# Recurrent two-layer kernel: the LSTM cell state made by a scan of three terms a row, with f behind i and g

## The diff under test

The gates of a half no longer come in one tanh. i and g of a half come first, then f; each has its own signal. VectorE makes u = (1+i)g alone. The cell state is then one `tensor_tensor_scan` along a row: three terms for each column, state = factor * state + addend, with factors (0, tanh f, 1) and addends (c/2, c/2, u), so the state ends as c/2 (1 + tanh f) + u. The two copies of c/2 are written for both halves by one new instruction, `keep_c`, in place of two updates. The copies of input sums into PSUM are split in three: i and g; o0, f0 and o1 (one unused copy of a g1 block goes with them); and f1, which shares a bank with half 1's cell state and comes after `keep_c`. The copy with f0 and o stands ahead of half 1's h on VectorE. The turn of the first layer's sums always stands behind half 1's h, y of a step is made in the next step, and the transpose of `x_acc` stands at the end of the third step of a group instead of the start of the fourth. The lead of the first layer stays at eight steps.

```diff
@@ -9,20 +9,26 @@
 F = HALVES * LANES
 PHASES = LANES // BATCH
 GROUPS = T // PHASES
-HALF0, HALF1 = "ifg", "ifgoo"
-IFG = 3
-IFG0, IFG1, OUT0, OUT1 = range(4)
-BLOCKS = (IFG, IFG, 1, 1)
-FIRST = (0, IFG, 2 * IFG, 2 * IFG + 1)
-
-GATE_RUNS = ((0, 2, 0.5), (2, 3, 1.0), (3, 5, 0.5), (5, 6, 1.0), (6, 8, 0.5))
-G_BLOCKS = (2, 5)
+ORDER = ("i0", "g0", "i1", "g1", "o0", "f0", "o1", "f1")
+I, G, O, F_ = ([ORDER.index(f"{gate}{k}") for k in range(2)] for gate in "igof")
+
+PLACE = ((0, 0), (0, BATCH), (1, 0), (1, BATCH), (2, BATCH), (3, 0), (3, BATCH), (5, 0))
+BANKS = 6
+GATE_BANKS = (0, 1, 2, 3, 5)
+IG_BANKS, FO_BANKS = slice(0, 2), slice(2, 4)
+C_BANKS = slice(4, 6)
+
+GATE_RUNS = ((0, 1, 0.5), (1, 2, 1.0), (2, 3, 0.5), (3, 4, 1.0), (4, 8, 0.5))
 
 SUM_SCALE = 0.25
 SPLITS = 3
 RING = 2
+X1_RING = 2
 LEAD = 2 * PHASES
...
-        gates = [sbuf(f"gates{k}", [128, IFG + 1, BATCH]) for k in range(HALVES)]
+        tanh_ig = [sbuf(f"tanh_ig{k}", [128, 2, BATCH]) for k in range(HALVES)]
         tanh_o = sbuf("tanh_o", [128, HALVES, BATCH])
-        terms = [sbuf(f"terms{k}", [128, 2, BATCH]) for k in range(HALVES)]
+
+
+        factors = [sbuf(f"factors{k}", [128, BATCH, TERMS]) for k in range(HALVES)]
+        addends = sbuf("addends", [128, HALVES, BATCH, TERMS])
...
-            def gate_tanh(k, t):
-                act.wait_ge(gate_sums_ready[k], t + 1)
-                nc.scalar.activation(gates[k][:, 0:IFG], gate_acc[:, IFG0 + k, 0:IFG * BATCH], TANH, scale=SUM_SCALE) \
-                    .then_inc(gates_ready[k], 1)
+            def ig_tanh(k, t):
+                act.wait_ge(ig_sums_ready[k], t + 1)
+                nc.scalar.activation(tanh_ig[k][:], gate_acc[:, k, 0:2 * BATCH], TANH, scale=SUM_SCALE) \
+                    .then_inc(ig_ready[k], 1)
+
+            def f_tanh(k, t):
+                act.wait_ge(f_sums_ready[k], t + 1)
+                nc.scalar.activation(factors[k][:, :, 1], sums_of(F_[k]), TANH, scale=SUM_SCALE).then_inc(f_ready[k], 1)
 
             def out_tanh(k, t):
                 act.wait_ge(o_sums_ready[k], t + 1)
-                nc.scalar.activation(tanh_o[:, k], gate_acc[:, OUT0 + k, 0:BATCH], TANH, scale=SUM_SCALE)
+                return nc.scalar.activation(tanh_o[:, k], sums_of(O[k]), TANH, scale=SUM_SCALE)
 
...
             for t in range(T):
-                gate_tanh(0, t)
-                gate_tanh(1, t)
+                ig_tanh(0, t)
+                f_tanh(0, t)
+                ig_tanh(1, t)
+                f_tanh(1, t)
                 out_tanh(0, t)
                 c_tanh(0, t)
-                out_tanh(1, t)
+                out_tanh(1, t).then_inc(o_ready, 1)
                 c_tanh(1, t)
                 rnn_tanh(t + LEAD)
 
...
@@ -297,38 +324,57 @@
                 dve.wait_ge(x_acc_ready, g + 1)
                 if g > 0:
 
-                    dve.wait_ge(o_put, g * PHASES)
-                nc.vector.transpose(x_sums[:], x_acc[:, 0:GATES * F]).then_inc(x_sums_ready, 1)
-
-            def put_ifg(t):
+                    dve.wait_ge(f1_put, g * PHASES)
+                nc.vector.transpose(x_sums[:, 0:GATES * F], x_acc[:, 0:GATES * F]).then_inc(x_sums_ready, 1)
+
+            def put(banks, first, t):
+
+                count = banks.stop - banks.start
+                part = x_sums[:, LANES * first:LANES * (first + 2 * count)] \
+                    .rearrange("q (b n c) -> q b n c", b=count, c=LANES)
+                return nc.vector.tensor_copy(gate_acc[:, banks, 0:2 * BATCH].rearrange("q b (n c) -> q b n c", c=BATCH),
+                                             part[:, :, :, cols(t)])
+
+            def put_ig(t):
 
                 dve.wait_ge(x_sums_ready, t // PHASES + 1)
-                part = x_sums[:, 0:2 * IFG * LANES].rearrange("q (k n c) -> q k n c", k=HALVES, c=LANES)
-                return nc.vector.tensor_copy(gate_acc[:, IFG0:IFG0 + HALVES, 0:IFG * BATCH]
-                                             .rearrange("q k (n c) -> q k n c", c=BATCH), part[:, :, :, cols(t)])
-
-            def put_o(t):
-
-                dve.wait_ge(x_sums_ready, t // PHASES + 1)
-                part = x_sums[:, 2 * IFG * LANES:].rearrange("q (k c) -> q k c", c=LANES)
-                nc.vector.tensor_copy(gate_acc[:, OUT0:OUT0 + HALVES, 0:BATCH], part[:, :, cols(t)]) \
-                    .then_inc(o_put, 1)
-
-            def make_terms(k, t):
-                dve.wait_ge(gates_ready[k], t + 1)
+                put(IG_BANKS, I[0], t)
+
+            def put_fo(t):
+
+
+                dve.wait_ge(o_ready, t)
+                put(FO_BANKS, G[1], t)
+
+            def put_f1(t):
+
+                dve.wait_ge(c_kept, t)
+                nc.vector.tensor_copy(sums_of(F_[1]), x_sums[:, LANES * F_[1]:LANES * F_[1] + LANES][:, cols(t)]) \
+                    .then_inc(f1_put, 1)
+
+            def make_u(k, t):
+                dve.wait_ge(ig_ready[k], t + 1)
+                nc.vector.scalar_tensor_tensor(out=addends[:, k, :, TERMS - 1], in0=tanh_ig[k][:, 0], scalar=1.0,
+                                               in1=tanh_ig[k][:, 1],
+                                               op0=ALU.add, op1=ALU.mult).then_inc(u_ready[k], 1)
+
+            def make_c(k, t):
+                dve.wait_ge(u_ready[k], t + 1)
+                dve.wait_ge(f_ready[k], t + 1)
                 if t > 0:
-                    dve.wait_ge(c_kept[k], t)
-                nc.vector.scalar_tensor_tensor(out=terms[k][:], in0=gates[k][:, 0:2], scalar=1.0,
-                                               in1=gates[k][:, 2:4],
-                                               op0=ALU.add, op1=ALU.mult).then_inc(terms_ready[k], 1)
-
-            def update(k, out):
-                return nc.vector.scalar_tensor_tensor(out=out, in0=terms[k][:, 1], scalar=0.5,
-                                                      in1=terms[k][:, 0], op0=ALU.mult, op1=ALU.add)
-
-            def make_c(k, t):
-                dve.wait_ge(terms_ready[k], t + 1)
-                update(k, new_c[k]).then_inc(c_ready[k], 1)
+                    dve.wait_ge(c_kept, t)
+                nc.vector.tensor_tensor_scan(sums_c[:, k].rearrange("q c n -> q (c n)"),
+                                             factors[k][:].rearrange("q c n -> q (c n)"),
+                                             addends[:, k].rearrange("q c n -> q (c n)"), 0.0,
+                                             ALU.mult, ALU.add).then_inc(c_ready[k], 1)
+
+            def keep_c(t):
+
+                for k in range(HALVES):
+                    dve.wait_ge(c_ready[k], t + 1)
+                nc.vector.tensor_scalar(addends[:, :, :, 0:2],
+                                        sums_c[:, :, :, TERMS - 1:].broadcast_to([128, HALVES, BATCH, 2]), 0.5, None,
+                                        ALU.mult).then_inc(c_kept, 1)
 
...
                 if s == LEAD - 1:
                     turn_x_sums(0)
                     dve.wait_ge(bits_set, 1)
-                    put_ifg(0).then_inc(ifg_put, 1)
-                    put_o(0)
+                    put_ig(0)
+                    put_fo(0)
+                    dve.wait_ge(c_zeroed, 2 * HALVES + 1)
+                    put_f1(0)
             for t in range(T):
-                if t % PHASES == PHASES - 1 and t + 1 < T:
-                    turn_x_sums(t // PHASES + 1)
-                make_terms(0, t)
+                make_u(0, t)
+                if t > 0:
+                    make_y(t - 1)
                 make_c(0, t)
-                make_terms(1, t)
+                make_u(1, t)
                 if t + 1 < T:
-                    put_ifg(t + 1)
+                    put_ig(t + 1)
                 make_c(1, t)
                 make_h(0, t)
-                if t % PHASES > 0:
-                    rnn_turn(t + LEAD)
+                if t + 1 < T:
+                    put_fo(t + 1)
                 make_h(1, t)
-                if t % PHASES == 0:
-                    rnn_turn(t + LEAD)
+                rnn_turn(t + LEAD)
+                keep_c(t)
                 if t + 1 < T:
-                    put_o(t + 1)
-                for k in range(HALVES):
-                    update(k, gates[k][:, IFG]).then_inc(c_kept[k], 1)
-                make_y(t)
+                    put_f1(t + 1)
+                if t % PHASES == PHASES - 2 and t + PHASES < T:
+                    turn_x_sums(t // PHASES + 1)
+            make_y(T - 1)
 
...
             def lstm_step(t, p):
                 pe.wait_ge(lstm_h_ready[0], t + 1)
-                lstm_products(p, 0, IFG0, 0, IFG)
-                lstm_products(p, 0, IFG1, 0, EARLY)
+                lstm_product(p, 0, I[0], G[0], I[1], G[1])
+
 
                 pe.wait_ge(lstm_h_ready[1], t + 1)
-                lstm_products(p, 1, IFG0, 0, IFG).then_inc(gate_sums_ready[0], 1)
-                lstm_products(p, 0, IFG1, EARLY, IFG)
-                lstm_products(p, 1, IFG1, 0, IFG).then_inc(gate_sums_ready[1], 1)
-
-                pe.wait_ge(o_put, t + 1)
```

(101 more changed lines are left out.)

## The computation

```python
# layer 0: plain RNN
xW = einsum('ntd,dh->nth', x, Wx0) + b0
h  = tanh(h @ Wh0 + xW_t)                 # each step
x  = x + h_all
# layer 1: LSTM
xz = einsum('ntd,dk->ntk', x, Wx1) + b1
z  = xz_t + h @ Wh1                       # each step
ai, af, ao, ag = split(z, 4)
c  = sigmoid(af) * c + sigmoid(ai) * tanh(ag)
h  = sigmoid(ao) * tanh(c)
out = x + h_all
```

## Where the time went without the edit

| what | value |
|---|---|
| time, median of 3 runs | 509.08 us (508.63 to 509.82) |
| profiled execution: time, span | 508.6 us, 506.8 us |
| TensorE matmul busy | 474.1 us (94%) |
| TensorE weight load busy | 408.8 us (81%) |
| VectorE busy | 379.8 us (75%) |
| ScalarE busy | 300.4 us (59%) |
| gate products (L450) in the chain that ended last | 56% of the span |
| weight load idle before the gate products, ended by VectorE's h (L335) | 70.1 us |
| VectorE transpose of `rnn_acc` (L286), mean of one | 250 ns |
| VectorE transpose of `x_acc` (L301), mean of one | 444 ns |

### Profiler output for the unedited kernel

One profiled execution on the slowest core, in us unless ns is written; L12 is line 12 of the kernel. 1 busy time (PEld: TensorE's weight loads), 2 busy tenths in 40 slices (PEclk: granted clock), 3 DMA queues, 4 the chain that ended last, 5 costly groups with the idle time before them and its releaser, 6 DMA issues.

```text
span 506.8 us, 87083 instructions
## 1 busy us (share of the span) xinstructions
PE 474.1 (94%) x39640; PEld 408.8 (81%) x39640; DVE 379.8 (75%) x3180; ACT 300.4 (59%) x1810; POOL 58.6 (12%) x261
## 2 busy tenths in 40 slices
PE   7489999999999999999999999999999999999997
PEld 3378888888888888888888888888888888888886
DVE  5247778777777777777777887777777777777776
ACT  3236666666666666666666666666666656666655
POOL 2001111111111111111111111111111111111100
PEclk9759999999999999999999999999999999999999
DMA  8200000000000000000000000000000000000000
GB/s 268 118 10 11 16 14 11 17 16 12 14 17 13 11 17 14 11 17 16 12 14 17 14 11 17 16 9 16 17 11 14 17 14 12 16 17 11 13 17 11
DMA packets 29180, 11.62 MB, mean 23 GB/s; under 512 B 28208, under 2 KB 28480, under 8 KB 28736
## 3 DMA queue, kind: packets, MB, share of 16 engines
q1 hardware_dynamic: 28824, 11.06, 8.3%
q10 hardware_dynamic: 296, 0.01, 0.0%
HBM read 6.86 MB, written 2.10 MB: 18 GB/s over the span
## 4 chain that ended last, share of the span: by engine, by line
PE 84%; DVE 8%; issue 3%; ACT 3%; DMA 1%; SPq 0%; ACTq 0%; DVEq 0%
PE gate_acc L450 56%; PE rnn_acc L408 15%; PE x_acc L408 12%; ACT gates L241 3%; DVE terms L321 2%; DVE gate_acc L307 2%; DVE lstm_h L335 1%; DVE bank L326 1%; DMA b_parts<-b_split 1%; DMA biases<-biases_dram 1%; DVE rnn_turned L286 0%; SPq L156 0%; DVE biases L361 0%; DVE b_split L359 0%; ACT rnn_h L235 0%
## 5 line engine op out<-in xcount | busy, mean ns | idle before, releaser
L450 PEld LDWEIGHTS gate_acc<-lstm_h,lstm_wh 128*32 128x32 f32 x32768 | 313.0, 110 | 77.9 <-DVE lstm_h L335 70.1
L450 PE MATMUL gate_acc<-lstm_h,lstm_wh 128*32 128x8 f32 x32768 | 334.8, 179 | 22.9 <-DVE lstm_h L335 17.3
L241 ACT ACTIVATE gates<-gate_acc 128x24 f32<-128x24 f32 x512 | 97.8, 191 | 125.3 <-PE gate_acc L450 92.9
L321 DVE SCALAR_TENSOR_TENSOR terms<-gates 128x16 f32<-128x16 f32 x512 | 89.5, 175 | 93.1 <-ACT gates L241 87.1
L408 PE MATMUL rnn_acc<-rnn_wh,rnn_h 128*8 128x64 f32 (+3 forms) x4224 | 112.3, 224 | 3.0 <-ACT rnn_h L235 2.9
L202 POOL TENSOR_TENSOR x<-x_down,rnn_h 128x16 f32<-128x16 f32 x256 | 57.3, 224 | 431.1 <-DVE y_down L343 321.5
L326 DVE SCALAR_TENSOR_TENSOR bank<-terms 128x8 f32<-128x8 f32 x512 | 89.6, 175 | 9.1
L250 ACT ACTIVATE bank<-bank 128x8 f32<-128x8 f32 x512 | 83.0, 162 | 16.8 <-DVE bank L326 2.0
L335 DVE SCALAR_TENSOR_TENSOR lstm_h<-tanh_o,bank 128x8 f32<-128x8 f32 x512 | 83.3, 163 | 8.8 <-ACT bank L250 0.7
L246 ACT ACTIVATE tanh_o<-gate_acc 128x8 f32<-128x8 f32 x512 | 89.6, 175 | 0.1
L232 ACT ACTIVATE rnn_h<-rnn_turned 128x16 f32<-128x16 f32 x256 | 55.3, 216 | 50.8 <-DVE rnn_turned L286 32.1
(11 more groups left out here) (32 smaller groups left out, 72.7 us busy)
## 6 DMA issues: line engine op xcount, KB each, us to landing
x_mm<-x_dram SPq DMA_DIRECT2D x65, 32.0 KB, 1.7
x_mm<-x SPq DMA_DIRECT2D x64, 32.0 KB, 1.7
y_dram<-y_down SPq DMA_DIRECT2D x64, 32.0 KB, 1.5
x_down<-x_dram SPq DMA_DIRECT2D x1, 1888.0 KB, 7.4
lstm_wx<-lstm_wx_dram SPq DMA_DIRECT2D x1, 1024.0 KB, 7.4
lstm_wh<-lstm_wh_dram SPq DMA_DIRECT2D x1, 1024.0 KB, 9.3
rnn_wx<-rnn_wx_dram SPq DMA_DIRECT2D x1, 256.0 KB, 3.0
rnn_wh<-rnn_wh_dram SPq DMA_DIRECT2D x1, 256.0 KB, 3.3
```

The lines of the kernel that those rows point to most:

```text
L241: nc.scalar.activation(gates[k][:, 0:IFG], gate_acc[:, IFG0 + k, 0:IFG * BATCH], TANH, scale=SUM_SCALE) \
L321: nc.vector.scalar_tensor_tensor(out=terms[k][:], in0=gates[k][:, 0:2], scalar=1.0, in1=gates[k][:, 2:4], op0=ALU.add, op1=ALU.mult).then_ ...
L450: last = nc.tensor.matmul(gate_acc[LANES * j:LANES * j + LANES, b, BATCH * i:BATCH * i + BATCH], lstm_wh[:, k, j, LANES * n:LANES * n + LA ...
```

## Expected

The prediction took a loop of latencies from h to h as the bound, with TensorE full in a group's first step; 1.90 + 1.76 + 1.76 + 1.93 = 7.35 us a group, about 3 us less over 64 groups: 506 us, range 492 to 518.

## On the chip

The kernel now needs 4.8% more time.

The changed kernel takes 533.96 us (533.64 to 534.36) against 509.31 us of the kernel before: ratio 1.048, 95% interval 1.046 to 1.050. It is slower by about 25 us, where 3 us less was forecast.

A forecast was written before the change was run, and what follows sets the result against it.

The forecast's parts named there:

- the loop of an ordinary step: From one step's h to the next: 1.83 us before the change, forecast at about 1.69 us after it.
- The product's stage, 0.21 us, leaves the path: In the latency loop: the scan follows the tanh of f at once, so the product's 0.21 us drops out.
- 0.05 to 0.08: In the cell update: the 24-element scan was estimated to take this many us more than the update it replaces.
- TensorE allows the second and third step 1.76 us: Second and third steps of a group: 1.76 us each, as the next group's input products fill most idle time.
- The fourth step takes 1.93 us: Last step of a group: the input sums' transpose ends some 0.3 us later, giving the gain back; 1.93 us.
- The first step takes 1.90 us, TensorE being full: First step of a group: TensorE's weight loads leave no idle time before the next gate products; 1.90 us.
- The strongest way to the other side: Later transpose and put of f1, slower scan: fourth step 2.05 us, others win nothing more, 514 us; no own chance.

## Review

### Why the prediction was wrong

The forecast put the loop of an ordinary step at 1.69 us in place of 1.83, a group of four steps at 7.35 us and the kernel at 506 us. A group took 7.85 us and the kernel 534.0.

- **"The product's stage, 0.21 us, leaves the path": wrong, and the first step that failed.** The scan was to follow the tanh of f at once. That looked only at f, whose sum comes last. i and g now have a product of their own, and the scan needs it as well: in one step of the trace, tanh of i and g at 271.65 us, their product u at 271.87, scan at 272.08. The stages are the same as before. What is saved is the distance from 64 gate loads to 48 ahead of the first tanh (523 to 399 ns, 0.12 us). The scan takes 217 ns in place of 175 (0.04 us more, where 0.05 to 0.08 had been put down, a figure that came from no row), and the tanh of c comes 30 ns later after the cell state, as the tanh of o stands ahead of it. The loop could run in about 1.80 us in place of 1.83, not in 1.69. Only the first step of a group reached that.
- **"TensorE allows the second and third step 1.76 us": wrong by 0.29 and 0.14 us; here lies the larger part of the loss.** Two causes, about equal, each shown by a run.
  - *y moved into the next step.* y, the output, is the last reader of x1, the first layer's output; it frees the buffer of x1, and so sets when the next x1 is copied for TensorE. Made in the next step it moved the copy's issue from 0.87 us ahead of the second step to 0.21. A hold (a pause between weight loads) of some 90 ns, ending 852 ns after that issue, then fell into the gate loads in 58 of 61 groups, and in 15% of the groups TensorE waited for the landing. With y alone put back the kernel took 524.9 us in place of 534.0: 8 to 9 us. What in the copy, or in GpSimd's addition just ahead of it, holds TensorE stays open.
  - *h comes while the input products still run.* The gate loads start, and are held 67 to 85 ns at the fifth load. In the kernel before h came later: by the modelled ends the last 256-column product outlasted the start of the gate loads by 0.15 to 0.21 us there, without a hold, and by 0.27 to 0.28 us in the changed kernel. With these products cut to 32 columns the changed kernel fell to 524.5 us, while the same cut left the kernel before where it was (ratio 1.0006): 8 to 9 us. The longer load phase also pushes the first layer's and the input products back, towards the next h.
- **"The fourth step takes 1.93 us": right in the mechanism, short in size (2.06).** The transpose ended late and delayed the scan by 0.12 us, as its cut to 32 columns showed. But that cut (most of the transposed sums left out) alone won 1 to 3 us, as the next step then began 0.17 us after h. With the edge of TensorE's loop moved behind the second step that lag was 53 ns again and the fourth step 1.905 us (median): the gate loads end later, so the return to the loop's head had come onto the path. (The whole kernel took 534.2 us there, since its start and its end became slower.)
- **"The first step takes 1.90 us, TensorE being full": 1.84, and the reason was wrong.** In the kernel before, too, the step behind it began 53 ns after h; what made it 0.07 us longer than the others was a pause of 63 ns ahead of the fifth gate load, behind the return to the loop's head. The term came near by luck, and the return was missing from the sum: in the changed kernel it delayed the load behind the fourth step instead.
- **The strongest way to the other side was named with 514 us**: a late transpose and a slow scan, with a fourth step of 2.05 us. That step came out so (2.06), and the direction was the right one, but neither the copy of x1 nor the hold at the start of the loads was in it.

The main cause of the 25 us, outright: a loop of latencies that became at most 0.04 us shorter a step (1.83 to 1.79, the best median in any run), and an order of work in which three things that had just fitted came onto the path: the copy of x1 behind the late y, the input products ahead of the gates, and the transpose with the return of the loop. With y back in its step, and the input products and the transpose cut to 32 columns, the kernel took 510.1 us, within 0.4% of the kernel before. That this remainder lies above the kernel before, and not below, is put down by the trace alone to the loop's return, the wait for the put of f1 and a product u that took 235 ns in place of 170 beside GpSimd's addition.

The Trainium skill, in "Runtime: NRT & Kernel Launch", section "Instruction fetch mechanics", says that TensorE's instruction memory holds 2048 instructions, and that a taken branch whose target lies outside the current two-page window must first wait for its code to be fetched. The run with two groups in the loop body agrees: a group has about 1,240 TensorE records (39,644 loads and as many matmuls over 64 groups), two have 2,480, and the instruction packets of its queue rose from 6 to 383 and the time to 1385 us, with the granted clock at 0.50 for nearly all of it. The smaller lag at the edge of the one-group loop, with 6 packets in all, is not explained by that rule.

### What to carry to other kernels

Before a stage is struck from a latency loop, follow every operand of the last instruction back, not the one that arrives last today; splitting a batch of gates keeps one product for each. Then ask of each operation that is moved what it frees: here y, which nothing on the path reads, set when a transfer was issued. And where an engine's idle time ahead of a wait is 0.3 us, check what ends right there (long products, a loop's return, a transpose): an earlier h meets it. And where a loop's edge is moved, the start and the end of the kernel are to be read as well as the steps: here the steps gained 5 us, and the start and the end lost more.

### What the runs showed of the hardware

- TensorE's weight loads pause for about 90 ns, ending 852 ns after the issue of the 32 KB copy from one on-chip buffer to another, in 58 of 61 groups of the changed kernel; in two of them it came late with a late issue, and in the three groups with an early issue there was none. With the load of x issued one step later the pause stayed where it was, and none appeared behind the load.
- In the changed kernel four gate loads start within 20 ns behind 256-column products; the fifth is held 67 to 85 ns, until the first gate matmul starts.
- TensorE's return to the head of its loop (one group, about 1,240 records) takes 490 to 640 ns from the branch to the next gate load in most groups. It shows as a pause of 63 ns at the fifth load in the kernel before, and as a start 91 ns after h, in place of 53, in the changed one.
- An instruction of VectorE on 8 elements took 210 and 235 ns (medians) in place of 170 where GpSimd's addition ran beside it, and ended some 20 ns behind that.
- In a row, four tanh of 8 or 16 columns start 159 ns apart on ScalarE, with 182 to 184 ns each; the tanh of c starts 74 ns behind that of o.
- The scan of 24 elements a row takes 217 ns, the fused operation on 8 elements 161 to 175.
- A TensorE loop body of two groups made the kernel 2.7 times slower (1385 us), with 383 instruction packets in place of 6 and a granted clock of 0.50.
